# Layer 1's small weights and first expert weights loaded earlier, and one power for two layer norms

## What was changed

Eleven small weights of layer 1 are kept for the whole program and loaded by SyncE at the start of layer 0's experts. The first four pairs of layer 1's expert weights and the bias `b1` are loaded during the projection; token rows and weights get separate semaphores. In layer 0's attention, one power serves the first norm of quad n+1 and the second norm of quad n-3, and the first norm is applied by ScalarE instead of VectorE. VectorE computes `variances(n)` after `statistics(n + 1)` and `shifted_by(n)` at the end of its round n. The combine, layer 1's attention and the projection lose their own 6, 4 and 2 loads. `n_dma` was 10; `n_rows` is 4 and `n_weights` 6.

```diff
+def feed(sp, A, early, fed, q):
+    r = q % RING1
+    w1, w2, b2, fresh = fed["w1"], fed["w2"], fed["b2"], early[f"i_w{q % RING1}"]
+    sp.dma_start(w1[:, r], A["L1_ffn_W1"][2 * q:2 * q + 2].rearrange("e d h -> d e h")).then_inc(fresh, 16)
+    sp.dma_start(w2[:, r].rearrange("p e c d -> p (e c) d"),
+                 A["L1_ffn_W2"][2 * q:2 * q + 2].rearrange("e (c p) d -> p (e c) d", p=P)).then_inc(fresh, 16)
+    for e in range(2):
+        sp.dma_start(b2[:, r, e, :], A["L1_ffn_b2"][2 * q + e].partition_broadcast(P)).then_inc(fresh, 16)
+    sp.dma_start(b2[0:LAST1, r, 2, :], A["L1_ffn_b2"][2 * q].partition_broadcast(LAST1)).then_inc(fresh, 16)
+    sp.dma_start(b2[LAST1:P, r, 2, :], A["L1_ffn_b2"][2 * q + 1].partition_broadcast(LAST1)).then_inc(fresh, 16)
...
@@ layer0_attention
+        def made_at(n):
+            return n + 2
+        def sets(n):
+            return slice(0 if n + 1 < N else 1, 2 if n - 3 >= 0 else 1)
...
-                nc.gpsimd.tensor_tensor(rstd[:, n % 4, :], ve[:, n % 4, :], power[:], ALU.pow).then_inc(s["a_rstd"], 1)
...
-                nc.gpsimd.tensor_tensor(rstd1[:, n % 4, :], ve1[:, n % 4, :], power[:], ALU.pow).then_inc(s["a_rstd1"], 1)
...
+            def deviations(n):
+                both = sets(n)
+                pool.wait_ge(s["a_ve"], made_at(n))
+                if n >= 3:
+                    pool.wait_ge(s["a_xn"], done(n - 3))
+                if n >= 7:
+                    pool.wait_ge(s["a_xn1"], done(n - 7))
+                nc.gpsimd.tensor_tensor(rstds[:, (n + 1) % 4, both], ve[:, both], power[:, both],
+                                        ALU.pow).then_inc(s["a_rstd"], 1)
...
             fetch(0)
             fetch(1)
+            deviations(-1)
             for n in range(0, N + 8):
-                if n < N:
-                    deviation(n)
                 if 0 <= n - 8:
                     scatter(n - 8, range(0, QUAD // 2))
-                if 0 <= n - 3 < N:
-                    deviation1(n - 3)
+                if n < N + 3:
+                    deviations(n)
                 for m in more.get(n, ()):
                     fetch(m)
...
+            def normalised(n):
+                act.wait_ge(s["a_shift"], made_at(n - 1))
+                reuse(act, s["a_pR"], n, 3)
+                for j in range(QUAD):
+                    last = nc.scalar.activation(xn[:, n % 3, j, :], H[:, n * QUAD + j, :], ACT.Identity,
+                                                bias=shift[:, n % 4, j:j + 1], scale=rstd[:, n % 4, j:j + 1])
+                last.then_inc(s["a_xn"], 1)
...
+            def variances(n):
+                both = sets(n)
+                if n + 1 < N:
+                    dve.wait_ge(s["a_mv"], done(n + 1))
+                if n - 3 >= 0:
+                    dve.wait_ge(s["a_mv1"], done(n - 3))
+                if n >= 0:
+                    dve.wait_ge(s["a_rstd"], made_at(n - 1))
+                V.tensor_scalar_add(ve[:, both], moments[:, (n + 1) % 4, both, :, 1], EPS).then_inc(s["a_ve"], 1)
+            def shifted_by(n):
+                r, both = (n + 1) % 4, sets(n)
+                dve.wait_ge(s["a_rstd"], made_at(n))
+                V.scalar_tensor_tensor(shifts[:, r, both], moments[:, r, both, :, 0], -1.0, rstds[:, r, both], ALU.mult,
+                                       ALU.mult).then_inc(s["a_shift"], 1)
...
@@ layer0_experts, sync
+            for name, src in (("gamma", A["L1_attn_ln_gamma"].unsqueeze(1)), ("beta", A["L1_attn_ln_beta"].unsqueeze(1)),
+                              ("rbias", A["L1_attn_r_r_bias"].rearrange("n (d o) -> (n d) o", o=1)),
+                              ("wbias", A["L1_attn_r_w_bias"].rearrange("n (d o) -> (n d) o", o=1)),
+                              ("wq", A["L1_attn_Wqkv"][:, 0:D]), ("wk", A["L1_attn_Wqkv"][:, D:2 * D]),
+                              ("wv", A["L1_attn_Wqkv"][:, 2 * D:3 * D]), ("wr", A["L1_attn_Wr"]),
+                              ("angles", A["positions"]), ("wo", A["L1_attn_Wo"]),
+                              ("wh", A["L1_ffn_W_hash"][:, 0:PICKS1])):
+                sp.dma_start(held[name][:], src).then_inc(early["held"], 16)
...
@@ layer0_combine, tensor
-            pe.wait_ge(s["d_load"], 16 * n_load)
+            pe.wait_ge(early["held"], 16 * HELD)
...
@@ layer1_project, sync
+            sp.dma_start(fed["b1"][:], A["L1_ffn_b1"]).then_inc(early["i_b1"], 16)
+            for q in range(RING1):
+                feed(sp, A, early, fed, q)
+            sp.wait_ge(early["i_b1"], 16)
+            for q in range(RING1):
+                sp.wait_ge(early[f"i_w{q}"], 16 * 6)
...
@@ layer1_experts, sync and tensor
-            sp.dma_start(b1[:], A["L1_ffn_b1"]).then_inc(s["i_b1"], 16)
+                if q >= RING:
+                    feed(sp, A, early, fed, q)
...
-                pe.wait_ge(landed[r], 16 * n_dma * (q // RING + 1))
+                pe.wait_ge(landed[r], 16 * n_rows * (q // RING + 1))
...
                 pe.wait_ge(s["i_xT"], done(q))
+                pe.wait_ge(weights[q % RING], 16 * n_weights * (q // RING + 1))
```

More of the change, by code:

```diff
@@ L26 @@
 E1, CAP1, PICKS1 = 64, 320, 2
+RING1 = 4
+LAST1 = CAP1 - 2 * P
+HELD = 11
 SLOTS1 = E1 * CAP1
@@ L235, in tower @@
         ones = keep("ones", [P, P], BF16)
+        held = {name: keep(f"held_{name}", [P, width]) for name, width in
+                (("gamma", 1), ("beta", 1), ("rbias", 1), ("wbias", 1), ("wq", D), ("wk", D), ("wv", D), ("wr", D),
+                 ("angles", TILES), ("wo", D), ("wh", PICKS1))}
+        early = sems("", dma="held i_b1 i_w0 i_w1 i_w2 i_w3")
         met = sems("met_rows met_experts")
@@ L249, in tower @@
                 meet(blk, met["met_rows"])
-                layer0_experts(nc, blk, sems, ps, ident, filler, plan, source, w1, w3, w2, XS0, YT0, XS1, YT1)
+                layer0_experts(nc, blk, A, sems, ps, ident, filler, plan, source, w1, w3, w2, XS0, YT0, XS1, YT1, held, early)
                 meet(blk, met["met_experts"])
+            fed = {"w1": keep("i_w1", [P, RING1, 2, HID]), "w2": keep("i_w2", [P, RING1, 2, HID // P, D]),
+                   "b1": keep("i_b1_t", [P, E1, HID // P]), "b2": keep("i_b2", [P, RING1, 3, D])}
             c1 = ctx.enter_context(ExitStack())
             wnT = c1.enter_context(nc.sbuf_tensor("wnT", [P, P, TILES], F32))
-            layer0_combine(nc, blk, A, sems, ps, H, ident, wnT, YT0, BD)
+            layer0_combine(nc, blk, A, sems, ps, H, ident, wnT, YT0, BD, held, early)
         sems.clear()
@@ L258, in tower @@
             readT = c1.enter_context(nc.sbuf_tensor("readT", [P, P, TILES], F32))
-            layer1_attention(nc, blk, A, sems, banks, ident, wnT, readT, BD)
+            layer1_attention(nc, blk, A, sems, banks, ident, wnT, readT, BD, held, early)
             meet(blk, met["met_attention"])
-            layer1_project(nc, blk, A, sems, ps, H, ident, before, ones, readT, XN3, XS1)
+            layer1_project(nc, blk, A, sems, ps, H, ident, before, ones, readT, XN3, XS1, held, early, fed)
             meet(blk, met["met_project"])
             c1.close()
-            layer1_experts(nc, blk, A, sems, ps, ident, XS1, YT1)
+            layer1_experts(nc, blk, A, sems, ps, ident, XS1, YT1, early, fed)
             meet(blk, met["met_layer1"])
@@ L378, in layer0_attention @@
         causal = sb("causal", [P, P])
-        power = sb("power", [P, QUAD])
+        power = sb("power", [P, 2, QUAD])
         warm = sb("warm", [P, 1])
@@ L385, in layer0_attention @@
         br = sb("br", [P, GROUPS, EPG0])
-        st, mv = sb("st", [P, QUAD, 6]), sb("mv", [P, 4, QUAD, 2])
-        ve, rstd = sb("ve", [P, 4, QUAD]), sb("rstd", [P, 4, QUAD])
+        st, moments = sb("st", [P, QUAD, 6]), sb("moments", [P, 4, 2, QUAD, 2])
+        ve, rstds, shifts = sb("ve", [P, 2, QUAD]), sb("rstds", [P, 4, 2, QUAD]), sb("shifts", [P, 4, 2, QUAD])
+        mv, mv1 = moments[:, :, 0], moments[:, :, 1]
+        rstd, rstd1 = rstds[:, :, 0], rstds[:, :, 1]
+        shift, shift1 = shifts[:, :, 0], shifts[:, :, 1]
         xn = sb("xn", [P, 3, QUAD, D])
@@ L395, in layer0_attention @@
         psum, rsum = sb("psum", [P, 2, QUAD]), sb("rsum", [P, 2, QUAD])
-        st1, mv1 = sb("st1", [P, QUAD, 6]), sb("mv1", [P, 4, QUAD, 2])
-        ve1, rstd1 = sb("ve1", [P, 4, QUAD]), sb("rstd1", [P, 4, QUAD])
-        shift1 = sb("shift1", [P, 4, QUAD])
+        st1 = sb("st1", [P, QUAD, 6])
         x1T = sb("x1T", [P, 2, QUAD * P])
@@ L459, in layer0_attention @@
         ROUTE_B, ROUTE_C = 23, 4
-        s = sems("a_const a_made a_fill a_dests a_steps a_st a_mv a_ve a_rstd a_xn a_pT a_xT a_pQ a_pK a_pV a_qT a_kT "
-                 "a_pL a_max a_prob a_den a_rsum a_vs a_pR a_h a_st1 a_mv1 a_ve1 a_rstd1 a_shift1 a_xn1 a_pT1 a_x1T a_pG a_logit "
+        s = sems("a_const a_made a_fill a_dests a_steps a_st a_mv a_ve a_rstd a_shift a_xn a_pT a_xT a_pQ a_pK a_pV a_qT a_kT "
+                 "a_pL a_max a_prob a_den a_rsum a_vs a_pR a_h a_st1 a_mv1 a_xn1 a_pT1 a_x1T a_pG a_logit "
```

(94 more changed lines are left out.)

## The computation

```python
h = tok(x, w)
h = h + L0_attn(layernorm(h))
h = h + L0_ffn(layernorm(h))     # routed to 16 experts: silu(x W1) * (x W3) W2
h = h + L1_attn(layernorm(h))    # 8 heads, relative positions
h = h + L1_ffn(layernorm(h))     # 64 hashed experts: gelu(x W1 + b1) W2 + b2
```

## Baseline

| what | value |
|---|---|
| median of 3 runs | 1938.17 us (1938.0 to 1940.29) |
| profiled execution, its own time | 1940.03 us |
| its span | 1938.3 us |
| TensorE busy | 1641.0 us (85%) |
| VectorE busy | 1075.3 us (55%) |
| ScalarE busy | 889.6 us (46%) |
| GpSimd busy | 963.2 us (50%) |
| GpSimd's first power starts | 12.81 us |
| variances of the second quad ready | 15.89 us |
| last scatter of layer 0's attention ends | 284.96 us |
| first load of the combine issued | 1075.70 us |
| first load of layer 1's attention issued | 1189.11 us |
| first load of the projection issued | 1372.15 us |
| first load of layer 1's experts issued | 1567.17 us |

### Profiler output for the unedited kernel

How to read it: one execution, slowest core, us unless ns; L and a number is a source line. 1 busy time by engine, 2 the same in 40 slices (tenths; PEclk the granted TensorE clock), 3 DMA queues, 4 the chain that set the end, 5 groups by cost and what they waited for, 6 DMA issues and landing times. The chain is left out here.

```text
span 1938.3 us, 44956 instructions
## 1 busy us (share of the span) xinstructions
PE 1641.0 (85%) x13854; PEld 1423.1 (73%) x13854; DVE 1075.3 (55%) x3456; ACT 889.6 (46%) x1800; POOL 963.2 (50%) x1000
## 2 busy tenths in 40 slices
PE   5888609999999999999999597999666439999990
PEld 3655409999999999999999363666665338888880
DVE  3688775555555555555553693888588702222214
ACT  3655404445444454444443384666544324444440
POOL 7888773333343455333336452434177735555551
PEclk9988759999999999999999797999866569999995
DMA  4333212211221222211211484333011057666648
GB/s 119 108 99 116 70 56 62 53 52 53 56 61 52 58 67 71 58 51 50 53 37 45 147 271 163 105 100 105 6 53 35 14 147 198 179 166 164 174 124 268
DMA packets 202822, 187.33 MB, mean 97 GB/s; under 512 B 26855, under 2 KB 169333, under 8 KB 200674
## 3 DMA queue, kind: packets, MB, share of 16 engines
q1 hardware_dynamic: 163872, 129.55, 23.6%
q0 software_dynamic: 30128, 46.52, 8.0%
q10 hardware_dynamic: 8594, 8.40, 1.3%
HBM read 114.46 MB, written 78.99 MB: 100 GB/s over the span
## 5 line engine op out<-in xcount | busy, mean ns | idle before, releaser
L1224 POOL DMA_INDIRECT YT<-e_y_t,e_place x131 | 132.8, 1014 | 382.1 <-DVE e_y_t L1394 382.1
L1296 PE MATMUL ps<-w,e_g_t 128*128 (+1 forms) x2256 | 300.2, 276 | 0.0
L1325 ACT ACTIVATE e_gate_t<-ps 128x512 f32<-128x512 f32 x282 | 168.5, 597 | 271.4 <-PE ps L1265 271.4
L1265 PE MATMUL ps<-e_xT,e_w1s 128*128 128x128 f32 x2096 | 278.2, 276 | 0.4 <-ACT e_xT L1332 0.4
L1272 PE MATMUL ps<-e_xT,e_w3s 128*128 128x128 f32 x2096 | 277.7, 276 | 0.0
L1296 PEld LDWEIGHTS ps<-w,e_g_t 128*128 128x128 f32 x2256 | 274.2, 192 | 2.3 <-issue 0.8
L1265 PEld LDWEIGHTS ps<-e_xT,e_w1s 128*128 128x128 f32 x2096 | 256.4, 193 | 0.6 <-ACT e_xT L1332 0.6
L1272 PEld LDWEIGHTS ps<-e_xT,e_w3s 128*128 128x128 f32 x2096 | 256.0, 193 | 0.0
L2392 POOL DMA_INDIRECT YT<-i_y_t,i_place x160 | 155.4, 971 | 175.6 <-DVE i_y_t L2450 84.3
L1380 DVE TENSOR_TENSOR e_g_t<-e_gate_t,ps 128x512 f32<-128x512 f32 x282 | 193.6, 687 | 44.3 <-PE ps L1272 38.1
L2416 ACT ACTIVATE i_h_t<-ps,i_b_t 128x320 f32<-128x320 f32 x256 | 131.8, 527 | 184.6 <-PE ps L2481 183.1
(11 more groups left out here) (315 smaller groups left out, 2825.8 us busy)
## 6 DMA issues: line engine op xcount, KB each, us to landing
i_w<-in_L_ffn_W SPq DMA_DIRECT2D x64, 512.0 KB
f_bd<-BD SPq DMA_DIRECT2D x128, 128.0 KB, 2.6
BD<-d_pos SPq DMA_DIRECT2D x15, 1024.0 KB, 4.8
w<-in_L_ffn_W SPq DMA_DIRECT2D x48, 256.0 KB
XS<-filler SPq DMA_DIRECT2D x32, 325.0 KB
i_x<-XS SPq DMA_DIRECT2D x64, 130.0 KB
YT<-filler SPq DMA_DIRECT2D x32, 256.0 KB
d_got<-YT SPq DMA_DIRECT2D x16, 512.0 KB, 6.0
```

The lines of the kernel that those rows point to most:

```text
L1224: nc.gpsimd.indirect_dma_start(out=YT0, out_offset=bass.IndirectOffsetOnAxis(ap=place[:, n % RING:n % RING + 1], axis=0), in_=y[:, n % RIN ...
L1265: last = nc.tensor.matmul(p1[p][:, bass.ts(c, P)], of, xT[:, n % 2, :], start=True, stop=True)
L1296: last = nc.tensor.matmul(py[v % 3][:, 0:D], g[:, p, c, :], w2[:, e, c, :].rearrange("p o d -> p (o d)"), start=(c == 0), stop=(c == CH - 1))
L1325: nc.scalar.activation(gate[:, p], p1[p][:], ACT.Silu).then_inc(s["e_gate"], 1)
```

## Timing with the edit

The edit hardly moved the run time (-0.45%).

| | before | after |
|---|---|---|
| median of 5 runs | 1939.83 us (1938.0 to 1940.29) | 1930.78 us (1929.89 to 1932.48) |
| span of the profiled execution | 1938.3 us | 1930.8 us |

The ratio is 0.9955, 95% interval 0.9944 to 0.9967: faster by 0.45%, or 9.05 us between the medians. The forecast was 16.2 us, from 1938.2, the median of the first three runs of before, to 1922 us; the time came out 8.8 us above that, 0.2 us inside the upper end of the range. The two profiled spans differ by 7.5 us, and the trace says stage by stage where. A stage runs from its first instruction to that of the next.

What follows compares the result with a forecast made beforehand. Layer 0's attention was taken as bound by GpSimd's work, four stage starts by waits for small loads. 2.6 + 2.7 + 2.9 + 2.2 + 5.8 = 16.2 us; 1938.2 - 16.2 = 1922 us, range 1915 to 1931.

Steps and rivals of the forecast that it cites:

- the step of the forecast that failed for the joint power: Layer 0's attention: the stage lasts as long as GpSimd's work, so joint powers shorten it, net 2.6 us.
- The terms of that sum: Layer 0's attention: GpSimd's powers fall from 33.9 to 28.2 us, 4.6 counted as gain, 2.0 lost waiting, net 2.6.
- the first wait: Layer 0's attention: GpSimd's second power waits for the second quad's statistics, ready at 15.9 against 13.9, losing 2.0 us.
- the next step: Layer 0's attention: moving the normalisation from VectorE to ScalarE costs nothing, as neither is the bottleneck.
- The way to slower that was named: Layer 0's attention: joint powers wait for two quads' statistics, engines in lockstep, 2 us in 16 rounds, near 1950; slower 0.03.
- The stage starts: Combine, layer 1's attention, projection, experts: an engine waits for small loads; moving them gains 2.7, 2.9, 2.2, 5.8 us.

## Looking back

### Why the prediction was right about the loads and wrong about the sum

The main cause of the measured outcome: the earlier loads bring about 12 us, the joint power brings nothing, and the move of the first norm from VectorE to ScalarE makes layer 0's attention about 5 us longer. With the loads alone the kernel took 1927.25 us (ratio 0.9934); after, it took 1930.78 (0.9955). With joint powers and the norm left on VectorE it took 1927.55 (0.9940), and the stage, from the start to GpSimd's first instruction of layer 0's experts, was 287.94 us long, against 293.35 after. Four idle operations per round, added to that kernel at the same place in ScalarE's order, made the stage 7.7 us longer and the time 1933.74 us (0.9969).

The forecast was 1922 us, a gain of 16.2; the medians gained 9.05. Point by point:

- The forecast took layer 0's attention to last as long as GpSimd's work, since GpSimd waited there for almost nothing but its own issue. That held only as long as the other engines were ahead of it. In the kernel before, the variances of the second norm were ready 10.5 us ahead of GpSimd's power for quad 6, and 0.08 us ahead for quad 14. The stage ends 71.0 to 71.5 us after that power in every kernel, so a shorter GpSimd could not end it sooner. This is the step of the forecast that failed for the joint power: 2.6 us of net gain were counted, and with the norm on VectorE the stage ended at 287.94 us with joint powers and at 287.91 with separate ones. The terms of that sum were right by themselves: a joint power takes 1673 ns (1640 used), GpSimd's powers take 28.5 us instead of 33.9, and the first wait is 2.09 us (2.0). The rest was lost in further waits, 5.6 us in all with the norm on VectorE. VectorE has the variances of both norms only in the round of the power (a round takes each engine one quad further), where the old order had those of the first norm a round ahead; how much that adds was not measured apart.
- The larger miss is the next step, that the normalisation moved to ScalarE "costs nothing there, for neither is the bottleneck". ScalarE was busy 116.95 us of the first 285, and looked idle. But each round is a chain through the engines: TensorE's transposes, ScalarE's copy `xT` of them, queries and logits, VectorE's maxima, ScalarE's exponentials, and back to the statistics that GpSimd's power needs. From the first to the last of these copies the 15 rounds took 182.9 us before and 190.5 after; 6.0 of these 7.6 us arose in the first five. From quad 8 on the chain took 13.4 us a round before and 13.6 after, while GpSimd needed 12.4 and 12.0. So the chain was the slower of the two there, and GpSimd, which had fallen behind it in the first rounds, caught up: before, just at quad 14; after, by 155 us, and from there it waited. The cost of the move was forecast as 0 and is 5.4 us, the difference of one profile each of two kernels (287.94 and 293.35); between the medians of their times it is 3.2 us.
- The Trainium skill, "Perfetto Trace Analysis", section "Optimizing Scalar/DVE Operations", says that offloading some work to ScalarE may make sense if VectorE is saturated. Here it was not: it had waits of 8.4 us for logits and 16.8 us for exponentials. The runs agree with the condition: the move, off a VectorE with such waits, cost 5.4 us net.
- The way to slower that was named, engines in lockstep through the joint power, named the right symptom (GpSimd waits for the variances, 9.8 us after) and the wrong cause. With joint powers and the norm on VectorE the stage was as long as with two. With two separate powers and the norm on ScalarE it grew by 12.1 us against the loads alone, part of which may come from a shift that this kernel makes later.
- The stage starts were right in mechanism. Combine 3.5 us gained (2.7 forecast), layer 1's attention 3.6 (2.9), layer 1's experts 7.0 (5.8). In the projection 0.6 instead of 2.2: TensorE starts 2.1 us sooner within the stage, but the first scatter of that stage, on which GpSimd's run of 128 scatters hangs, comes only 0.95 us sooner (28.40 us after the stage's first load instead of 29.35). Where the rest of it is lost was not followed further.
- Layer 0's experts, forecast as unchanged, took 0.3 to 1.3 us longer in each of the six kernels with the early loads. Whether the eleven small loads do this was not tested.

### What to carry to other kernels

An engine that is half idle is not free: in a round that passes through every engine, count how much longer the round's own chain becomes, and compare it with the pace of the engine that sets the time, even if that engine shows no waits now. One sign of the slack is the wait ahead of the instruction that others need: after the start ScalarE waited 9.6 us in 15 rounds before its copy `xT` (19.3 less the first 9.7), or 0.64 us a round, and 1.65 us were put in front of it. That gives the sign and not the size: 1.0 us a round over 15 rounds would be 15 us, and they grew by 7.6.

An engine that never waits need not be what sets the time. Compare when its inputs were ready with when it took them, instruction by instruction: the variances here were ready 10.5 us ahead of GpSimd in the middle of the stage and 0.08 us near its end, without one wait to show for it, and then 5.4 us less work on GpSimd's powers (28.5 instead of 33.9) gained nothing.

Small loads at the head of a stage are worth moving: about 12 us here, without a change to the work of any stage.

### What the runs showed of the hardware that was not expected

GpSimd's power of 128x8 took 1673 ns and that of 128x4 took 1048 ns: doubling the elements cost 0.63 us, so joining two saves 0.42 us of the 2.10. An estimate from these two rows is 0.42 us for the instruction and 0.16 us for each column of 128.

Two powers with the norm on ScalarE ran between 1931.36 and 1940.47 us in 12 runs, while the kernel before stayed within 1938.3 to 1940.83 in 17 runs on the same chip. The times go with the mean granted TensorE clock: 0.913 to 0.914 in the four runs up to 1932.92 us, 0.906 to 0.911 in the eight from 1935.79 us on, and 0.908 to 0.911 in the 17 of the kernel before. Why this kernel is granted a clock that differs from run to run is not shown.
